# Blocks of 128 nodes with a short last block, and a preparation with 25 nodes a partition, in a three-layer graph attention kernel

## The diff under test

1. A block has 128 nodes. There are still 25 blocks: 24 full ones and a last one of 53 nodes. Full blocks keep 18 tiles; the last has 8 (`TILES_END`), so 4 pairs and 2 groups. All counts of semaphores go by sums over blocks (`PAIRS0`, `GROUPS0`). After the last block's pairs, the back work of the block before it, which lay at pairs 5 to 8, follows in a row, ahead of the last block's own.
2. In the preparation a partition holds 25 consecutive nodes: x is loaded as (partition, 25 nodes) into its own place `XI`, ahead of the weights on ACT's queue, and ACT copies it to `X` later. Turned chunks are written to `xT` with a step of 25 elements, and the score matmuls read `xT` with that step. The source scores come in five chunks in banks of their own, each copied and stored at once. The destination scores are computed in a second set of 25 matmuls in block order, 7 of them behind `src_turned` and 18 behind `flags_summed`.
3. The padding is made and stored as 19 numbers on each of 128 partitions; its store comes ahead of the copy of src. The weights of layers 2 and 3 load at the end of SP's preparation instead of early.
4. The limit of edges is a column (`room`): 18 x 128 for full blocks, 8 x 128 for the last.

```diff
-NODES = 125
-BLKS = N // NODES
+NODES = 128
+BLKS = -(-N // NODES)
+XP = N // BLKS
+TILES_END = 8
+TRAIL = 19 * P
+def pairs(i):
+    return PAIRS_B if i < BLKS - 1 else TILES_END // 2
+def groups(i):
+    return -(-pairs(i) // 3)
...
-    padD, padS = xT[0:1, 1, 0:TRAIL].bitcast(I32), xT[32:33, 1, 0:TRAIL].bitcast(I32)
+    padD, padS = sb([P, TRAIL // P], I32), sb([P, TRAIL // P], I32)
...
+        sp.wait_ge(sem("pads_made"), 3)
+        sp.dma_start(dst_p[LEAD + E:PADALL].rearrange("(p e) -> p e", p=P), padD).then_inc(sem("dst_padded"), 16)
+        sp.dma_start(dst_p[0:LEAD].unsqueeze(0), lead).then_inc(sem("dst_padded"), 16)
         sp.dma_start(src_p[LEAD:LEAD + E].rearrange("(p e) -> p e", e=425), src.rearrange("(p e) -> p e", e=425)).then_inc(sem("src_padded"), 16)
+        sp.dma_start(src_p[LEAD + E:PADALL].rearrange("(p e) -> p e", p=P), padS).then_inc(sem("src_padded"), 16)
+        for c in range(NCH):
+            sp.wait_ge(sem("X_copied"), c + 1)
+            sp.wait_ge(sem("dve_made"), dve_count(f"x_scored{c}"))
+            sp.dma_start(feats[0].rearrange("(p k) c -> p k c", k=BLKS)[:, c * CB:(c + 1) * CB, :],
+                         X[:, c * CB:(c + 1) * CB, :]).then_inc(sem("feats0_out"), 16)
...
-        for t in range(TB):
+        for t in range(2 * pairs(i)):
...
+        for c in range(NCH):
+            act.dma_start(XI[:, c * CB:(c + 1) * CB, :], x.rearrange("(p k) c -> p k c", k=BLKS)[:, c * CB:(c + 1) * CB, :]).then_inc(sem("x_in"), 16)
         act.dma_start(Wt[0], w["W"].rearrange("(d p) c -> p d c", p=P)).then_inc(sem("score_weights0"), 16)
...
-            nc.scalar.activation(xT[:, 0, 4 * k * NODES:(4 * k + n) * NODES], ps[5 + k % 2][:, 0:n * NODES], ACT.Copy).then_inc(sem("xT_made"), 1)
+            nc.scalar.activation(xT[:, 0, :].rearrange("f (p k) -> f k p", k=BLKS)[:, 4 * k:4 * k + n, :],
+                                 ps[5 + k % 2][:, 0:n * XP].rearrange("f (k p) -> f k p", p=XP), ACT.Copy).then_inc(sem("xT_made"), 1)
+        for c in range(NCH):
+            nc.scalar.activation(X[:, c * CB:(c + 1) * CB, 0:P], XI[:, c * CB:(c + 1) * CB, :], ACT.Copy).then_inc(sem("X_copied"), 1)
...
-        for k in range(4):
+        for k in range(2):
             turn_x(k)
         pe.wait_ge(sem("dve_made"), dve_count("starts_found"))
...
-        for b in range(BLKS):
-            last = nc.tensor.matmul(ps[7][0:NODES, 8 * b:8 * b + 8], lhsT=xT[:, 0, b * NODES:(b + 1) * NODES], rhs=vv[0][:, 0, :], start=True, stop=True)
-        last.then_inc(sem("pe_prep"), 1)
+        columns = xT[:, 0, :].rearrange("f (p k) -> f k p", k=BLKS)
+        for k in range(BLKS):
+            last = nc.tensor.matmul(ps[XBANK[k // CB]][0:XP, 4 * k:4 * k + 4], lhsT=columns[:, k, :], rhs=vv[0][:, 0, 0:4], start=True, stop=True)
+            if k % CB == CB - 1:
+                last.then_inc(sem("pe_prep"), 1)
+        def node_scores(first, end):
+            for b in range(first, end):
+                last = nc.tensor.matmul(ps[7][0:nodes(b), 128 + 4 * b:132 + 4 * b], lhsT=xT[:, 0, b * NODES:b * NODES + nodes(b)], rhs=vv[0][:, 0, 4:8], start=True, stop=True)
+            return last
...
+            if not more:
+                turn_row(B - 1)
+                score_row(B - 1)
                 heads(B)
```

More of the change, by code:

```diff
@@ L107, in wide, with nodes, before @@
     return ap.unsqueeze(axis).broadcast_to(shape)
+def nodes(i):
+    return min(NODES, N - i * NODES)
+def pairs(i):
+    return PAIRS_B if i < BLKS - 1 else TILES_END // 2
+def groups(i):
+    return -(-pairs(i) // 3)
+def before(of, B):
+    return sum(of(b % BLKS) for b in range(B))
 def general_path(nc, mem, ps, sem, entered, x, src, dst, params, out):
@@ L1697, in fast_act @@
                 skip_runtime_bounds_check_because="clamped when made")
-            for p in range(PAIRS_B):
+            for p in range(pairs(i)):
                 if p == 3 and prior:
@@ L1777, in spread_windows @@
                 pe.wait_ge(lsem("row_scores"), 2 * BLKS * l.number)
-            for g in range(GB):
-                last = nc.tensor.matmul(ps[3][0:GR, g * l.H:(g + 1) * l.H], lhsT=gt[B % 2].rearrange("p t w -> p (t w)")[:, g * GR:(g + 1) * GR],
-                                        rhs=dnode[l.number % 2][:, i, 0:l.H], start=True, stop=True)
+            for g in range(groups(i)):
+                last = nc.tensor.matmul(ps[3][0:GR, g * l.H:(g + 1) * l.H], lhsT=gt[B % 2].rearrange("p t w -> p (t w)")[0:nodes(i), g * GR:(g + 1) * GR],
+                                        rhs=dnode[l.number % 2][0:nodes(i), i, 0:l.H], start=True, stop=True)
             last.then_inc(lsem("d_windows"), 1)
@@ L1836, in heads @@
             l, i = placed(B)
-            s = l.number
+            s, n = l.number, nodes(i)
             if B == 0:
```

247 lines of the change are left out of this document (137 added, 110 removed).

## What the kernel has to compute

```python
h = (x @ W).reshape(n, h_, c_)
e = (h * a_src).sum(-1)[src] + (h * a_dst).sum(-1)[dst]
e = jnp.where(e > 0, e, 0.2 * e)
w = jnp.exp(e - segment_max(e, dst)[dst])
alpha = w / (segment_sum(w, dst)[dst] + 1e-16)
out = segment_sum(h[src] * alpha[:, :, None], dst)
```

## The kernel as it stood

| | us |
|---|---|
| median of 3 runs | 1950.58 (1949.48 to 1951.79) |
| the profiled execution's own time | 1949.09 |
| its span, first to last instruction | 1947.1 |
| GpSimd busy (1,379 instructions) | 1365.8 |
| TensorE busy, matmuls | 1340.1 |
| DVE busy | 858.8 |
| ACT busy | 351.2 |
| first gather of layer 1 starts | 75.42 |
| first gather of layer 2, of layer 3 | 687.23, 1310.27 |
| last gather starts | 1904.5 |

### Its profile

The page is one execution under the profiler, slowest core; times in us unless marked ns, Lnnn a source line. Parts: engine busy times, 40 slices in busy tenths (PEclk is TensorE's granted clock), DMA queues, the critical chain, the costliest instruction groups (busy, mean ns, idle before and its releaser), DMA issues.

```text
span 1947.1 us, 26120 instructions
## 1 busy us (share of the span) xinstructions
PE 1340.1 (69%) x8636; PEld 1281.3 (66%) x8636; DVE 858.8 (44%) x2616; ACT 351.2 (18%) x1059; POOL 1365.8 (70%) x1379
## 2 busy tenths in 40 slices
PE   4257777777777736777777777763777777777776
PEld 3147677767676736677777777763777777776776
DVE  2534444444443413344434443432555555555554
ACT  1001111111111101111111111110222222222223
POOL 2477777777777367777777777717777777777771
PEclk9985555555555658888888888885888888888888
DMA  3422222233232234444444444414444444444441
GB/s 102 111 59 69 69 69 70 70 75 72 70 70 69 50 99 112 119 118 118 118 119 118 118 120 122 122 50 113 119 119 118 120 118 120 120 119 119 119 116 26
DMA packets 118549, 191.08 MB, mean 98 GB/s; under 512 B 25057, under 2 KB 81732, under 8 KB 118394
## 3 DMA queue, kind: packets, MB, share of 16 engines
q0 software_dynamic: 58032, 151.42, 30.3%
q1 hardware_dynamic: 56791, 35.91, 6.4%
q10 hardware_dynamic: 3582, 1.99, 0.4%
HBM read 178.80 MB, written 10.86 MB: 97 GB/s over the span
## 4 chain that ended last, share of the span: by engine, by line
POOL 50%; issue 17%; PE 17%; DMA 6%; DVE 5%; DVEq 1%; ACTq 1%; ACT 1%; SPq 1%; POOLq 0%
POOL mem L1574 50%; PE ps L1831 9%; DMA mem<-feats,mem 5%; PE ps L1849 2%; DVEq L2193 1%; PE ps L1819 1%; ACTq L1634 1%; DVE mem L2088 1%; DMA feats<-mem 1%; PE ps L1796 1%; PE ps L1788 1%; SPq L1486 1%; PE ps L1746 1%; PE ps L1853 1%; DMA mem<-in_x 0%
## 5 line engine op out<-in xcount | busy, mean ns | idle before, releaser
L1574 POOL DMA_INDIRECT mem<-feats,mem x1350 | 1349.8, 1000 | 504.7 <-issue 397.9
L1831 PE MATMUL ps<-mem 128*128 128x128 f32 x4500 | 809.6, 340 | 4.2 <-DVE mem L2115 4.2
L1831 PEld LDWEIGHTS ps<-mem 128*128 128x128 f32 x4500 | 737.1, 248 | 10.3 <-DVE mem L2115 3.5
L1661 ACT ACTIVATE mem<-ps 128x240 f32 (+5 forms) x675 | 207.2, 307 | 1054.6 <-PE ps L1831 1036.9
L1796 PE MATMUL ps<-mem 128*72 128x48 f32 (+1 forms) x150 | 36.5, 340 | 445.0 <-DVE mem L2059 445.0
L1796 PEld LDWEIGHTS ps<-mem 128*72 128x72 f32 (+1 forms) x150 | 24.8, 222 | 461.5 <-DVE mem L2059 461.5
L2088 DVE TENSOR_TENSOR mem<-mem 128x504 f32<-128x504 f32 (+1 forms) x225 | 165.5, 766 | 2.7 <-DVE mem L2078 0.2
L1849 PE MATMUL ps<-mem 128*125 128x64 f32 (+1 forms) x1200 | 159.6, 292 | 2.5 <-ACT mem L1661 2.5
L2056 DVE TENSOR_TENSOR mem<-mem,ps 128x72 f32<-128x72 f32 (+1 forms) x75 | 18.2, 243 | 320.0 <-DMA mem<-feats,mem 320.0
L1849 PEld LDWEIGHTS ps<-mem 128*125 128x125 f32 x1200 | 157.1, 210 | 3.0 <-ACT mem L1661 3.0
L2115 DVE TENSOR_TENSOR mem<-mem,ps 128x4 f32 (+2 forms) x600 | 98.6, 164 | 107.8 <-ACT mem L1661 104.9
(11 more groups left out here) (159 smaller groups left out, 1178.8 us busy)
## 6 DMA issues: line engine op xcount, KB each, us to landing
mem<-feats,mem POOLq DMA_INDIRECT x1350
mem<-dloc_d SPq DMA_DIRECT2D x225, 63.0 KB
feats<-mem SPq DMA_DIRECT2D x25, 127.9 KB
feats<-mem SPq DMA_DIRECT2D x25, 127.0 KB
mem<-mask_d SPq DMA_DIRECT2D x50, 63.3 KB
mem<-mask_d SPq DMA_DIRECT2D x25, 94.9 KB
feats<-mem SPq DMA_DIRECT2D x5, 322.3 KB
mem<-in_x ACTq DMA_DIRECT2D x5, 312.5 KB
```

The lines of the kernel that those rows point to most:

```text
L1574: pool.indirect_dma_start(out=rows[:, t, :], out_offset=None, in_=feats[l.number], in_offset=bass.IndirectOffsetOnAxis(ap=idx[:, i * TB + ...
L1661: nc.scalar.activation(o.rearrange("p (d h) w -> p d h w", h=l.H), i_, ACT.Copy).then_inc(lsem("evacuated"), 1)
L1831: last = nc.tensor.matmul(z[:, d * ZW:(d + 1) * ZW], lhsT=rows[:, 2 * p + k, d * P:(d + 1) * P], rhs=wide_weights(l, B, 2 * p + k), start= ...
```

## On the chip

New time over old: 0.9764, so faster.

| | before | after |
|---|---|---|
| median, us | 1950.03 (1947.61 to 1951.79, 4 runs) | 1902.39 (1899.21 to 1903.62, 4 runs) |
| profiled execution's span | 1947.1 | 1901.6 |
| first gather of layer 1 | 75.42 | 52.85 |
| layer 1, first gather to first gather | 611.8 | 606.5 |
| layer 2, the same | 623.0 | 611.0 |

The ratio is 0.9764, with a 95% interval of 0.9751 to 0.9777. The forecast was 1901.5 us, faster. Of the span's 45.5 us, 22.6 come from the preparation (forecast 28) and 22.9 from the ends of the layers (forecast 21).

A forecast was written before the change was run, and what follows sets the result against it. GpSimd's gather issue, the stretches at layer ends and the preparation were taken to set the time. Ends 21 plus preparation 28 us off 1949.1 gave 1900, so 1901.5 us for the median; own range 1892 to 1914, stated range 1886 to 1920.

The forecast's parts named there:

- the ends of the layers: From a layer's last blocks to the next first gather or the end: 21 us gained, between 12 and 27.
- The preparation, 28 us: Before layer 1: first gather at 47.5 instead of 75.4 us, 28 us gained, between 13 and 36.
- Strides: Preparation, xT in steps of 25 elements: 1 us allowed for writing it, scores kept at 10.65 us.
- One of the forecast's own signs of being wrong: Preparation's score matmuls on PE: the forecast is wrong if they take longer than 0.21 us.
- The rival with factor 1.57: Preparation, strided xT slow: scores 16.7 us, copies 2 more, gain only 13 us, 1916.5 us in all; chance 0.2.
- The block starts: Preparation: starts that PE needs before going on, ready at about 17 us instead of 20.1, earlier than x.
- DVE's waits, 12.6 us: Block 24's scores in each layer: DVE's waits for rows (4.8, 6.1, 1.7 us) go, 12.6 us gained.
- The rival that all 37.5 us count: Layer ends: the last consumers follow the earlier rows, gaining 37.5 less 3.2 us, 1888 us in all; chance 0.08.
- Third group, five pairs and the store, 8.4 us: Last block: one group fewer gains 2.3 us, five pairs fewer 9.3, the 53-row store costs 3.2.
- the half clock: Layer ends 1 and 2: if PE's clock doesn't rise to 2.4 GHz, heads(24) costs about 1.06 us more; counted in the range.
- The last store: Last block's store: 53 rows use one DMA engine, 1.4 us more in two layers, about 0.4 for the output.
- The move of row 23's tail: Last block: turn, copy and score of row 23 ahead of heads(24) cost 1.5 us in layers 1 and 2, nothing in 3.

The follow-up runs named there:

- the new order: Changed kernel with heads(24) ahead of row 23's turn and score, and block 26's windows built after block 24's row: 1893.0 us, ratio 0.9718.

## Afterwards

### Why the prediction was right, point by point

- **The time** (1901.5 against 1902.4) is closer than its sum, and that is partly luck: terms missed in both directions. The preparation brought 5.4 us less than its term and the ends 1.9 more, so the sum missed the profiled execution by 3.5 us (1900 against 1903.4). The forecast then put the median 1.5 us above that execution, and it lay 1.0 below.
- **The preparation, 28 us.** x was in at 20.7 (forecast 20) and the scores started at 30.3 (29.3). The step that was mis-sized is the stores: 15.6 us from the first store to the first gather, 19.8 measured (18.3 to 20.1 over the seven profiles with this preparation, so part of the miss is the spread). Of these 4.2 us, 125 packets on an engine at 115 instead of 103 ns make 1.5. The line through two packet sizes was too flat at its far end. The other 2.7 aren't separated: the row gathers of the preparation and the store of the local numbers, issued at 48.69, went through the same engines. That the stores went by five engines was right, and it was the largest lever left: at the first gather 7.8 us for the stores (5.4 against the earliest of the unsplit kernels), 7.0 more for the loads. The first gather came at 52.9, outside the 45 to 50 that the forecast had named.
- **Strides.** The forecast gave 1 us to the copies and nothing to the scores; measured were 1.2 and 1.2, the second mostly hidden by the stores. One of the forecast's own signs of being wrong came true: a score's load and matmul took 0.236 us instead of 0.21. The rival with factor 1.57 was too low for ACT's writes (1.09 / 0.59 = 1.85) and too high for TensorE's loads (1.11). The Trainium skill ("SBUF — State Buffer", "Door 1: The DMA port swizzle") has accesses beyond 16-byte lines pay; here ACT did, TensorE hardly.
- **The block starts.** Forecast 17, measured 21.7. The padding's wait went as forecast. In its place came the list of tile heads, at 11.2 instead of 7.1 (5.7 in the second profile of the kernel before). This was not among the costs: a load moved ahead on one queue delayed a load of another queue. With the loads split the delay was gone, which speaks for DMA engines that both had shared. It cost nothing on the path here, because TensorE was turning x's first eight pieces until 22.6. In four other profiles with these loads the list came at 12.6 to 15.3 us, and the scores started 0.5 to 1.1 us later behind x.
- **DVE's waits, 12.6 us.** All three went, and scores(24) came 15.1 us sooner behind scores(23). 11.8 of them are the ten tiles; the other 3.3 came with the step to 128 nodes and spread padding, for which the forecast had no term. The rival that all 37.5 us count fell, for the reason given.
- **Third group, five pairs and the store, 8.4 us** (2.3 + 9.3 - 3.2). Measured 9.4: 1.8, 3.4 and 4.2 by layers, for 0.8, 2.0 and 5.6. The sum is right in part by luck: by the kernel with 18 tiles and spread padding the five pairs and the third group are worth 7.2 us and not 11.6, and the step to 128 nodes, with a last block of 53, brought the cost of the store and 2.2 us more. In layer 3 TensorE stood still for 5.4 us and heads(24) ran at half clock, which cost 1.5 us, the size of the shortfall. The forecast had named the half clock for layers 1 and 2, as part of its range, and left it out of layer 3's term; it came in all three.
- **The last store.** +1.4 each were forecast for one engine; 1.6 and 1.3 were measured (4.59 - 3.01, 5.26 - 3.95). The Trainium skill ("DMA: Bandwidth & Descriptors", "Why a DMA increments its semaphore by 16 and not by 1") states the rule by which 53 rows go on one engine; no row ahead of the runs showed it. The runs bear it out: 53 rows one behind the other with 1 completion, 64 rows 2.4 us sooner with 16, 125 partitions on 5.2 busy engines.
- **The move of row 23's tail** was charged with 1.5 us in each of layers 1 and 2 and with nothing in layer 3. It cost more: the new order brought 8.9 us over the three layers. The forecast had named the wait for features(23) with heads(24) behind it, but in layers 1 and 2 not the two column sums that stand behind activate(23) on DVE, nor block 26's windows, which stand ahead of combine(23) (3.2 us in layer 1).
- **GpSimd's idle time** between layers 1 and 2 was 37.6 us (forecast 40). No stall showed between blocks 0 and 1 (0.3 us for the tables).

### What to carry to other kernels

Count a transfer's outermost dimension before anything else: here 125 rows used five DMA engines and 53 one, 64 used sixteen, and splitting 125 into 112 + 13 brought 7.8 us. Where a faster producer makes a wait vanish, the consumers' last steps become the end: order them by what the last result needs, and move the rest behind it. When padding is gathered, let it read different rows.

### What the runs showed that I had not expected

- 128-row gathers that all read row 0 take 655 ns a packet where other rows take 130. Eleven such tiles cost 5.0 to 6.7 us at the end of a layer, and 17.4 us in the kernel.
- Loads of x in 125 partitions (27.0% of 16 engines' time over 21 us, with the weights behind them) held up a small list of another queue from 7.1 to 11.2 us. Split into 112 and 13, the same bytes did not: 5.7.
- The wait that the profile named for the first gather (the flag at 52.58) was not what the gather waited for. With the stores split, it started 7.8 us sooner.
